# Splitting the folded first-FFN weight one software-pipeline turn earlier, on ScalarE and GpSimd

## What was changed

ScalarE's split of `w0_sum` moves from the middle of `body(-1)` to the end of turn -2, which is `peeled(-2)`. GpSimd's subtraction moves from `body(-1)` to the same place in `body(-2)`. Its wait for the broadcast loads stays in turn -1.

```diff
@@ ScalarE, body(i), between the x1 copies and the staged pieces
-                if i == -1:
-                    for c in range(DC):
-                        act.wait_ge(S["w0_add"], c + 1)
-                        act.activation(w0_h[:, c, 0:D], w0_sum[:, c, :], ACT.Copy).then_inc(S["w0_hi"], 1)
@@ ScalarE, peeled(i)
             def peeled(i):
+                if i == -2:
+                    for c in range(DC):
+                        act.wait_ge(S["w0_add"], c + 1)
+                        act.activation(w0_h[:, c, 0:D], w0_sum[:, c, :], ACT.Copy).then_inc(S["w0_hi"], 1)
                 if i == -1:
                     act.wait_ge(S["gate_in"], 16)
```

## The computation

```python
# x = x + L0_xattn(layernorm(x), ctx, ctx); then x = x + L0_ffn(layernorm(x), ...)
def _L0_ffn_ref(x, lora_A, lora_B, W, bias, lora_weights):
    h = jnp.einsum('bsd,nrd->nbsr', x, lora_A)
    coef = (SCALE * lora_weights)[:, None, None]
    lora_out = jnp.einsum('nbsr,nor->bso', h, lora_B * coef)
    base = jnp.einsum('bsd,od->bso', x, W) + bias
    return base + lora_out
```

## The kernel as it stood

| what | before |
|---|---|
| median of three executions | 727.8 us |
| profiled execution, its own time | 727.8 us |
| its span in the profile | 726.0 us |
| PE (TensorE) busy | 675.9 us, 93% of the span |
| PEld (TensorE weight load) busy | 488.6 us, 67% |
| DVE (VectorE) busy | 494.6 us, 68% |
| ACT (ScalarE) busy | 503.2 us, 69% |
| POOL (GpSimd) busy | 382.3 us, 53% |
| PE busy in 17.90 to 29.40 us (turn -1) | 6.59 of 11.50 us |
| PE busy in 41.70 to 60.00 us | 18.30 of 18.30 us |

### One profiled run, no edit

One profiled execution on the slowest core, in us unless ns is written; L12 is line 12 of the kernel. 1 busy time (PEld: TensorE's weight loads), 2 busy tenths in 40 slices (PEclk: granted clock), 3 DMA queues, 4 the chain that ended last, 5 costly groups with the idle time before them and its releaser, 6 DMA issues.

```text
span 726.0 us, 12481 instructions
## 1 busy us (share of the span) xinstructions
PE 675.9 (93%) x3952; PEld 488.6 (67%) x3952; DVE 494.6 (68%) x1125; ACT 503.2 (69%) x901; POOL 382.3 (53%) x465
## 2 busy tenths in 40 slices
PE   8689999999878988899999999999999999998894
PEld 3345555655454666677887787877878877876672
DVE  4787888878724857676776776776777767757412
ACT  3577878767525978778678688688697786785210
POOL 1558999987753134254554652652553554544433
PEclk9999999999998999999999999999999999999998
DMA  7234344353212310110110101101101101000000
GB/s 249 89 104 136 124 147 131 116 160 92 83 59 92 95 50 1 45 44 16 59 35 25 45 16 55 43 14 58 43 14 58 43 14 58 14 16 29 1 15 29
DMA packets 25783, 45.71 MB, mean 63 GB/s; under 512 B 3184, under 2 KB 4976, under 8 KB 25744
## 3 DMA queue, kind: packets, MB, share of 16 engines
q1 hardware_dynamic: 25744, 45.24, 19.7%
HBM read 36.84 MB, written 8.39 MB: 62 GB/s over the span
## 4 chain that ended last, share of the span: by engine, by line
PE 51%; ACT 16%; DVE 11%; issue 11%; POOL 10%; POOLq 0%; DVEq 0%; ACTq 0%
ACT x L422 6%; PE ps_b L1011 5%; ACT q_stack L422 5%; PE ps_b L1013 5%; PE ps_b L1012 5%; PE bank L1079 4%; PE ps_b L1049 4%; PE ps_a L1049 4%; PE wide L1011 4%; PE wide L1069 4%; PE wide L1013 3%; PE wide L1012 3%; POOL x_res L711 3%; DVE x_in L768 2%; POOL stage L688 2%
## 5 line engine op out<-in xcount | busy, mean ns | idle before, releaser
L422 ACT ACTIVATE q_stack<-qt_h 32x512 fp32r<-32x512 f32 x128 | 80.7, 630 | 1.9
L618 POOL TENSOR_TENSOR va<-mv,small 128x1 f32<-128x1 f32 x80 | 15.4, 192 | 124.1 <-DVE mv L991 78.6
L708 POOL TENSOR_TENSOR y_l<-y,y_h 128x512 fp32r<-128x512 f32 x16 | 20.6, 1290 | 110.4 <-ACT y_h L560 110.4
L1011 PE MATMUL ps_b<-down_h,ht_h 128*128 128x512 f32 x128 | 53.4, 418 | 3.4 <-DVE ht_l L955 2.7
L920 DVE RECIPROCAL y<-ps_b 128x256 f32<-128x256 f32 x32 | 55.9, 1748 | 0.0
L1011 PE MATMUL wide<-up_h,t_h 128*128 128x512 f32 x128 | 52.3, 408 | 1.2 <-DVE t_l L900 1.2
L1013 PE MATMUL wide<-up_h,t_l 128*128 128x512 f32 x128 | 50.7, 396 | 0.0
L1012 PE MATMUL wide<-up_l,t_h 128*128 128x512 f32 x128 | 50.6, 395 | 0.0
L1013 PE MATMUL ps_b<-down_h,ht_l 128*128 128x512 f32 x128 | 50.6, 395 | 0.0
L1012 PE MATMUL ps_b<-down_l,ht_h 128*128 128x512 f32 x128 | 50.5, 394 | 0.0
L620 POOL TENSOR_TENSOR rs<-va,small 128x1 f32<-128x1 f32 x80 | 44.0, 550 | 6.3
(11 more groups left out here) (203 smaller groups left out, 2180.4 us busy)
## 6 DMA issues: line engine op xcount, KB each, us to landing
x_in<-in_x SPq DMA_DIRECT2D x16, 256.0 KB, 2.7
ctx_t<-in_ctx SPq DMA_DIRECT2D x16, 256.0 KB, 2.6
x_res<-in_x SPq DMA_DIRECT2D x16, 256.0 KB, 2.6
x_in<-x_rows SPq DMA_DIRECT2D x16, 256.0 KB, 2.6
ctx_t<-in_ctx_turned SPq DMA_DIRECT2D x16, 256.0 KB, 2.9
x_res<-x_rows SPq DMA_DIRECT2D x16, 256.0 KB, 3.5
out<-stage SPq DMA_DIRECT2D x16, 256.0 KB, 2.0
x_rows<-x SPq DMA_DIRECT2D x8, 256.0 KB, 2.1
```

Of the source, the lines that this page charges most:

```text
L422: last = act.activation(out[STACK * part:STACK * (part + 1), p, :], halves[STACK * p:STACK * (p + 1), :].bitcast(F32), ACT.Copy)
L1011: pe.matmul(out_ps, w_hi, m_hi, start=start, stop=False)
```

## A guess before measuring

The prediction took TensorE to set the pace from about 41.5 us, with a chain of waits across ScalarE, VectorE and TensorE before that. It summed 727.8 + 3.4 = 731.2 us, range 728.9 to 733.4.

## Measured

New time over old: 1.0082, so slower.

| what | before | after |
|---|---|---|
| first comparison, median (range) of 7 and 7 executions | 731.43 (727.78 to 732.77) us | 735.93 (735.54 to 739.38) us |
| second comparison, another chip, 20 and 12 executions | 734.33 (727.98 to 738.41) us | 735.71 (733.83 to 738.56) us |
| profiled execution, its own time | 727.8 us | 734.63 us |
| its span | 726.0 us | 732.8 us |
| PE busy | 675.9 us | 681.9 us |

In the first comparison the changed kernel takes 1.0082 times as long, 95% interval 1.0059 to 1.0104: about 6.0 us by the ratio, 4.5 us by the medians. The second gave 1.0022 (0.9995 to 1.005), about 1.6 us, an interval that holds no difference as well. The change makes the kernel slower, by 0.6 to 1.0% in the first comparison and by an unproven 0.2% in the second; how much depends on what it is compared with, and that is a part of the finding.

A forecast was written before the change was run, and what follows sets the result against it.

The forecast's parts named there:

- The work moved was hidden where it was and can only cost in its new place: Pipeline fill: GpSimd's four subtractions (4.97 us) and ScalarE's 2.18 us are hidden, read only in turn 1; moving saves nothing.
- The weights end at 27.7 us, their transposes move by 3.7 us and some 3.4 us are left at the end: Tile 0: weights end at 27.7 instead of 22.7 us, TensorE's transposes start at 27.85 instead of 24.14; 3.4 us remain.
- From 41.5 us on TensorE has no gap, so nothing takes the delay back: After the pipeline fill, from about 41.5 us, TensorE works without a break, so the 3.4 us delay stays to the end.
- ScalarE's 2.2 us ahead of qf are covered by the later weights: ScalarE's earlier split ends qf 2.2 us later, delaying product and correlation; the weight transposes' 3.7 us delay covers this.
- The clock: a microsecond or two either way: First stretch after 41.5 us, at lower TensorE clock: more idle time before could lengthen or move it, 1-2 us either way.
- The base of 727.8 us: Whole kernel before the change: 727.8 us, the starting time to which the forecast added 3.4 us.

## Review

### Why the prediction was wrong

The main cause of the measured slowdown is the queue on GpSimd: its four subtractions (4.96 us), which ran in idle time before, now stand in front of the attention weights of tile 0, and TensorE's transposes of these start 3.4 us later (27.55 us against 24.14). With TensorE's clock held up in both orders by filler products, which are products on a constant that nothing reads, the new order took 731.94 us against 728.89, 3.05 us more. There TensorE waited for the last of these weight operations, and the chain of waits went through the subtraction. Doing the subtraction twice took another 5.7 us. The rest of the measured difference (4.5 us by the medians, 6.0 by the ratio) goes with TensorE's clock, which differs between executions of the same kernel. Whether the change also brings it down more often is open: all five profiles without fillers in which a part of this work was moved have a stretch at half clock between 21 and 37 us, and the one profile of the kernel before has none there.

- *The work moved was hidden where it was and can only cost in its new place.* Right. No comparison showed a gain.
- *The weights end at 27.7 us, their transposes move by 3.7 us and some 3.4 us are left at the end.* Right for the weights (27.5 us), and near for the cost: 3.05 us by the pair with the held clock. The transposes moved by 3.4 us in the profile, though there by two causes at once: a correlation at half clock ended at 27.56 us, the weights at 27.50.
- *From 41.5 us on TensorE has no gap, so nothing takes the delay back.* Not so between the two passes: in the profile before TensorE is busy for 11.22 us of the 16 from 212 to 228 us. The two profiled executions kept their distance through this (6.3 us at the correlation of turn 1, 6.8 us at the end), but those with the held clock went from 4.2 us at the same place to 2.2 us at 228 us and 4.0 us at the end.
- *ScalarE's 2.2 us ahead of qf are covered by the later weights.* Right with the clock held: TensorE still waits 0.76 us for the weights behind the later correlation. In the profile of the changed kernel, with the correlation at half clock, they were not covered. With ScalarE's split alone moved, the kernel took 1.002 times as long (0.9993 to 1.0047); with GpSimd's subtraction alone 1.0038 times (1.0005 to 1.007).
- *The clock: a microsecond or two either way.* Mis-sized, and taken for symmetric. With the next step this is where the prediction failed. In the profile of the changed kernel the clock was at half from 22 to 32 us, where it had been full; the correlation took 3.67 us instead of 2.00, the value transform 2.01 instead of about 1.1. The shift grew from 3.4 us at the transposes to 5.4 us at the next query transform (34.85 against 29.46) and 6.3 us at the correlation of turn 1: 6.3 - 3.4 = 2.9 us of the distance between the two profiled executions came behind the transposes.
- *The base of 727.8 us.* This term of the sum was mis-sized too, and by more: the kernel before took 731.43 us in the comparison. The changed kernel's 735.93 us lay 4.7 us above the predicted 731.2; by the medians 3.6 us of that are the base and 1.1 us the cost (4.5 us instead of 3.4). The base was the profiled execution and the median of three, the quick end of a wide spread. Over the three later chips the kernel before took 727.9 to 738.8 us, medians 734.1 to 735.6; those at a mean granted clock of 0.990 took 728 us and those at 0.972 took 738.3 to 738.8 us.

A part of this spread is the opening. TensorE's first products, on a blank tile, run at half rate at first (0.85 us from one to the next against 0.43), and the time at which it rises differs from execution to execution. In a profile of the old order with fillers from turn -1 on, in which it rose late, the LoRA products ran at half clock (3.78 us for 1.98), W's sum came late on VectorE, and the weights of tile 0 were late with the old order too (26.7 us instead of 22.7). With such an opening and fillers behind it, the new order was 1.0 us later at the correlation of turn 1, against 3.2 us, counted from the layer norm of tile 1, between the two traces with the clock held. That this is why the same change measured 1.0082 times in one comparison and 1.0022 (0.9995 to 1.005) in another is argued, not shown: only one execution of each kernel has a trace in a comparison, and that the first comparison's executions of before mostly had the good opening is taken from their times alone (727.78 to 732.77 us).

The opening is not the whole of it. The two executions that were 1.0 us apart ended 3.0 us apart, as the clock fell in different stretches between the passes. In six of the ten profiles it fell once more between 692 and 706 us, and the work behind that came 1.5 to 1.6 us later; the new order with the clock held is one of the six and the old order with the clock held is not, so this is in the 4.0 us between their spans. How often each of these falls occurs was not measured, so the 3.05 us between medians of 11 and 12 executions is the better figure for the order; by their scatter it is good to about a microsecond, which is an estimate.

The Trainium skill, TensorE: Matmul & The Clock Gate, Part 1, says that "the default state is throttled, and activity releases the throttle", and that the hardware looks at activity on a clock of its own that is not reset when a kernel starts, so that the point of the switch varies. The traces agree with the first: filler products in the waits kept the clock at 1.00 through 64 us and took 5 us off the kernel before (728.89 against 734.05 us). They agree with the second in that two profiles of the same changed kernel have the first query transform at 7.57 and at 8.51 us, after a later rise. The length of a single wait did not decide whether the clock fell: with ScalarE's split alone moved the correlation ran at full clock behind a wait of 2.91 us, with GpSimd's part alone moved at half clock behind one of 1.37 us.

### What to carry to other kernels

An operation moved to an earlier place on an in-order engine is in front of everything that the engine does there: read what now stands behind it, and whether TensorE waits for that, even if the moved operation is ready and its own reader is far away. While a pipeline fills, a profile is one draw of TensorE's clock: before a difference of half a per cent is predicted or believed, look at the spread of the kernel before and at the mean clock of each execution. Where the order alone is in question, measure both orders with the waits of TensorE filled; here that narrowed the kernel before from 727.9 to 738.4 us down to 727.6 to 731.2 us. It does not hold the clock behind the filled stretch: in the old order with fillers it was 1.00 up to 64 us and 0.97 in 200 to 400 us.

### What the runs showed of the hardware

The profile's granted clock did not show the first, slow stretch: it reads 1.00 from 0 to 8 us, but the starts of the blank tile's weight loads show the rise. In the kernel before:

```profile
4.19 0.30 PEld L1017 LDWEIGHTS wide<-xn 128*128 128x128 f32 x1 [0.52 <-issue]
4.72 0.19 PEld L1017 LDWEIGHTS wide<-xn 128*128 128x128 f32 x1 [0.24 <-issue]
5.15 0.19 PEld L1017 LDWEIGHTS wide<-xn 128*128 128x128 f32 x1 [0.24 <-issue]
```

and in the second profile of the changed kernel:

```profile
5.04 0.33 PEld L1017 LDWEIGHTS wide<-xn 128*128 128x128 f32 x1 [0.52 <-issue]
5.89 0.33 PEld L1017 LDWEIGHTS wide<-xn 128*128 128x128 f32 x1 [0.52 <-issue]
6.70 0.19 PEld L1017 LDWEIGHTS wide<-xn 128*128 128x128 f32 x1 [0.48 <-issue]
7.13 0.19 PEld L1017 LDWEIGHTS wide<-xn 128*128 128x128 f32 x1 [0.24 <-issue]
```

The step from start to start is 0.85 us between the two loads at 5.04 and 5.89 us and 0.43 us at full clock. It halves behind the load at 4.19 us, which is followed in 0.53 us, in the one, and behind that at 5.89 us in the other. The first query transform started at 7.39 us in the kernel before, at 7.57 us in the first profile of the changed kernel and at 8.51 us in its second. In the last the granted clock fell again, to a mean of 0.87 in 12 to 14 us and to 0.50 behind that, after TensorE had waited from 10.5 to 12.0 us for the product ahead of the correlation. The kernel before, with the early rise, had the same wait of 1.5 us there and kept its clock. With fillers ahead of that correlation the clock did not fall in either order, in one profile each; in the changed order this was with a late rise (first query transform at 8.30 us), in the order of before with an early one (7.35 us).
